# First attention layer rewritten: values in two array halves, denominators by a selecting product, layer norm inside the turn

**Profile.** How to read it: one execution, slowest core, us unless ns; L and a number is a source line. 1 busy time by engine, 2 the same in 40 slices (tenths; PEclk the granted TensorE clock), 3 DMA queues, 4 the chain that set the end, 5 groups by cost and what they waited for, 6 DMA issues and landing times.

```text
span 2015.5 us, 76372 instructions
## 1 busy us (share of the span) xinstructions
PE 1861.2 (92%) x32736; PEld 1382.0 (69%) x32736; DVE 1461.9 (73%) x2569; ACT 1123.1 (56%) x1294; POOL 1261.2 (63%) x724
## 2 busy tenths in 40 slices
PE   5999986798999999999999999999999999999984
PEld 4887873466667776767776677776777767777763
DVE  2445445776788787788787878787878777878764
ACT  2333322455566666666666666666666666666651
POOL 0000003867678787778787777877787877787840
PEclk8899987999999999999999999999999999999996
DMA  3000001113322224222242222322221412121310
GB/s 116 1 0 0 0 1 30 50 42 91 84 57 60 58 60 113 60 58 60 59 114 64 54 60 58 106 67 61 57 68 49 129 44 68 50 74 44 78 41 22
DMA packets 70192, 116.29 MB, mean 58 GB/s; under 512 B 18384, under 2 KB 21584, under 8 KB 68560
## 3 DMA queue, kind: packets, MB, share of 16 engines
q1 hardware_dynamic: 70096, 115.20, 21.4%
HBM read 19.72 MB, written 1.05 MB: 10 GB/s over the span
## 4 chain that ended last, share of the span: by engine, by line
PE 60%; issue 10%; POOL 7%; DVE 3%; ACT 3%; POOLq 0%; ACTq 0%; DVEq 0%
PE psum L470 21%; PE psum L349 8%; PE psum L516 7%; PE psum L491 7%; PE psum L528 6%; PE psum L510 5%; POOL t L1061 5%; PE psum L534 3%; ACT v_sb L607 2%; PE psum L482 1%; POOL xs L1033 1%; POOL t L1040 1%; ACT sq L597 0%; DVE prob L920 0%; DVE t L884 0%
## 5 line engine op out<-in xcount | busy, mean ns | idle before, releaser
L470 PE MATMUL psum<-cur,xs 128*128 128x512 f32 x1152 | 568.2, 617 | 25.6 <-ACT v_sb L607 9.0
L1040 POOL TENSOR_TENSOR t<-t 128x1024 f32<-128x1024 f32 x192 | 452.0, 2365 | 8.0 <-DVE t L886 8.0
L1061 POOL TENSOR_TENSOR t<-t,nrm 128x1024 f32<-128x1024 f32 x192 | 363.8, 1917 | 125.3 <-DVE shift L909 125.3
L884 DVE TENSOR_TENSOR t<-psum,rot_l 128x1024 f32<-128x1024 f32 x192 | 233.8, 1218 | 175.2 <-ACT sq L597 146.1
L597 ACT ACTIVATE sq<-psum 128x1024 f32<-128x1024 f32 x192 | 197.3, 1028 | 283.1 <-PE psum L470 283.1
L470 PEld LDWEIGHTS psum<-cur,xs 128*128 128x128 f32 x1152 | 199.3, 193 | 195.4 <-issue 165.2
L1050 POOL TENSOR_TENSOR sums<-sq 128x512 f32<-128x512 f32 x192 | 245.0, 1276 | 130.3 <-ACT sq L597 130.3
L349 PEld LDWEIGHTS psum<-ident,t 128*128 128x128 f32 x1664 | 189.6, 143 | 94.9 <-issue 92.5
L1033 POOL TENSOR_TENSOR xs<-state,one 128x256 f32<-128x256 f32 x48 | 30.2, 630 | 342.5 <-DVE state L857 324.4
L1067 POOL TENSOR_TENSOR prob<-prob,rden 128x1024 f32<-128x1024 f32 x96 | 182.7, 1903 | 93.3 <-DVE rden L930 93.3
L349 PE MATMUL psum<-ident,t 128*128 128x128 f32 x1664 | 211.1, 276 | 31.8 <-POOL t L1061 30.5
(11 more groups left out here) (107 smaller groups left out, 2829.1 us busy)
## 6 DMA issues: line engine op xcount, KB each, us to landing
v<-v_sb SPq DMA_DIRECT2D x576, 128.0 KB, 2.3
v<-v_sb SPq DMA_DIRECT2D x288, 64.0 KB, 2.0
stage<-weights SPq DMA_DIRECT2D x6, 1561.5 KB, 8.7
stage<-weights SPq DMA_DIRECT2D x6, 1024.0 KB, 5.2
out<-x_state SPq DMA_DIRECT2D x2, 512.0 KB, 3.2
stage<-scales SPq DMA_DIRECT2D x6, 128.0 KB, 9.5
cur<-wv SPq DMA_DIRECT2D x1, 512.0 KB, 5.3
cur<-wo SPq DMA_DIRECT2D x1, 512.0 KB, 5.3
```

Of the source, the lines that this page charges most:

```text
L470: last = nc.tensor.matmul(pair[:, c:c + BANK], xs[:, n * P:(n + 1) * P], cur[:, at + c:at + c + BANK], start=True, stop=True)
L884: nc.vector.tensor_tensor(c1, src.rearrange("p (h d) -> p h d", d=HD), own, ALU.mult)
L1040: nc.gpsimd.tensor_tensor(t1[:, t, half, :], t1[:, t, half, :], t2[:, half, :], ALU.add)\
L1061: nc.gpsimd.tensor_tensor(r, r, n, ALU.mult).then_inc(done[name], 1)
```

**Timings so far.**

| | before |
|---|---|
| median of 3 runs | 2006.1 us (2005.8 to 2011.14) |
| the profiled execution's own time | 2017.58 us |
| its span in the profile | 2015.5 us |
| TensorE matmul busy | 1861.2 us, 92% |
| VectorE busy | 1461.9 us, 73% |
| GpSimd busy | 1261.2 us, 63% |
| ScalarE busy | 1123.1 us, 56% |
| mean granted clock of TensorE | 0.967 |

**Task.**

```python
# x: (8, 256, 128);  taylor_exp(q) . taylor_exp(k) = 1 + s/4 + (s/4)^2/2 with s = q . k
q = (x @ Wq.T), k = (x @ Wk.T)   # 16 heads x 16
v = (x @ Wv.T)                   # 16 heads x 64
attn = einsum('bhid,bhjd->bhij', taylor_exp(q), taylor_exp(k)) * tril
y    = einsum('bhij,bhje->bhie', attn, v) / (attn.sum(-1) + EPS)
x1   = layernorm(x + y @ Wo.T)   # result of the first attention
x2   = x1 + ffn(x1)              # six layers, not changed
out  = layernorm(x2)
```

**Patch.**

- Weighted values: the values (64 columns) are now the stationary operand and the weights the moving one, so the result comes out already transposed, two heads in the two column halves of the array. The 16 transposes and the division in front of them are gone.
- Denominators: a product with a 0/1 matrix of 32 columns sums the weights over the keys into rows, four column groups of the array at a time. ScalarE copies them (adding epsilon), VectorE takes the reciprocal, a second 0/1 product spreads them over 128 partitions, and VectorE multiplies ScalarE's copy of the weighted values by them.
- Keys are projected twice with every other head zeroed, queries once, so that scores use 32 rows; six projection matmuls instead of eight.
- Layer norm and the transposition into the state are jobs of the turn; the pipeline is four turns deep instead of three. GpSimd takes the input copy and keeps `x1`.
- Loads: the first sequence and the first weights go first, with semaphores of their own; the first layer's weights go straight to `cur` instead of `stage`, and the four ScalarE copies of them fall away for that layer.

```diff
-L0_JOBS: "- - S0 V0 S1 V1 S2 OT0 OT1 AV0 S3 xT Wo S4 AV1 S5 qT S6 AV2 S7 - kT - AV3"
+PE0_JOBS = [("B0", 6), ("S3", 4), ("B1", 0), ("S4", 2), ("V0", 6), ("S5", 0), ("V1", 4), ("D0", 6), ("S6", 0),
+            ("z", 7), ("S7", 2), ("T", 4), ("W", 5), ("D1", 6), ("D2", 6), ("K", 4), ("D3", 6), ("Q", 2), ("A0", 0),
+            ("S0", 4), ("S1", 6), ("A1", 2), ("S2", 0)]
...
-                            nc.tensor.matmul(ps[:, c:c + HD + 1], pr[:, 0:P], v0[:, 0, h, :], start=True, stop=True)
-                            nc.tensor.matmul(ps[:, BANK + c:BANK + c + HD + 1], pr[:, P:SEQ], v0[:, 0, h, :],
-                                             start=True, stop=False)
-                            last = nc.tensor.matmul(ps[:, BANK + c:BANK + c + HD + 1], pr[:, SEQ:SEQ + P], v0[:, 1, h, :],
-                                                    start=False, stop=True)
-                    elif name == "OT":
-                        last = transposes(ps, [o0[:, k, c * P:(c + 1) * P] for c in range(NPAIR)])
+                    elif kind == "D":
+                        pe.wait_ge(made["p"], upto0(f"p{2 * n + 1}", i))
+                        for keys in range(TPS):
+                            for c in range(4):
+                                r = slice(c * WINDOW, (c + 1) * WINDOW)
+                                w = p0(2 * n + c // 2)[:, c % 2, keys * SEQ:keys * P + SEQ]
+                                last = nc.tensor.matmul(ps[r, keys * P:SEQ], pick_sets[:, n, :], w,
+                                                        start=(n == 0 and keys == 0), stop=(n == 3 and keys == 1),
+                                                        skip_group_check=True)
+                    elif kind == "A":
+                        for c in range(4):
+                            for keys in range(TPS):
+                                for g in range(2):
+                                    h = 8 * n + 2 * c + g
+                                    w = p0(4 * n + 2 * g + c // 2)[:, c % 2, keys * SEQ:keys * P + SEQ]
+                                    last = nc.tensor.matmul(pair[g * HD:(g + 1) * HD, c * SEQ + keys * P:(c + 1) * SEQ],
+                                                            v0[:, keys, h * HD:(h + 1) * HD], w,
+                                                            start=(keys == 0), stop=(keys == 1), skip_group_check=True)
+                    elif kind == "B":
+                        for c in (0, 2, 1, 3):
+                            r = slice(c // 2 * HALF, (c // 2 + 1) * HALF)
+                            last = nc.tensor.matmul(pair[:, c * SEQ:(c + 1) * SEQ], pick_rows[r, n, c % 2, :], rden0[r, :],
                                                     start=True, stop=True)
...
-            for s in range(SEQS):
-                if s >= 2:
-                    pe.wait_ge(state_made, s - 1)
-                transposes(psum[:, s % 2, :], [x1[:, s * TPS + t, :] for t in range(TPS)]).then_inc(turned, 1)
+                    elif kind == "T":
+                        pe.wait_ge(made["ln"], upto(i))
+                        last = transposes(ps, [xn[:, t, :] for t in range(TPS)])
...
+                weights(6)
+                weights(7)
+                transposed()
+                attended()
+                layer_norm()
+                inverses()
+                weights(0)
+                weights(1)
+                weighed(0)
+                weighed(1)
+                weights(2)
+                weights(3)
+                weights(4)
+                weights(5)
...
+            sp.dma_start(x_state[:, 0:TPS, :], x_tiles[:, 0:TPS, :]).then_inc(x_in, 16)
+            sp.dma_start(wq0_sb, wq0).then_inc(wq_in, 16)
+            sp.dma_start(wk0_sb, wk0).then_inc(wq_in, 16)
+            sp.dma_start(pick, c_pick).then_inc(pick_in, 16)
...
+            dve.wait_ge(mask_in, 32)
...
+            dve.wait_ge(pick_in, 16)
```

More of the change, by code:

```diff
@@ L85, with bank_of, __init__, instance @@
 LN_LAG = 2
-def bank_of(job, b):
+def bank_of(job, b, widths):
     name, bank = job
[L91 to L101, removed]
+    return bank <= b < bank + widths[name[:-1] if name[-1].isdigit() else name]
 def upto(i):
     return max(i + 1, 0) if isinstance(i, int) else i + 1
[L109 to L116, removed]
+class Turn:
+    def __init__(self, it):
+        self.it = it
+    def instance(self, name):
+        return self.it - AGE0[name]
+    def on(self, name):
+        i = self.instance(name)
+        return not isinstance(i, int) or 0 <= i < SEQS
+PARTS0 = {"S": 8, "s": 8, "p": 8, "D": 4}
+def series(name):
+    return name[0] if name[0] in PARTS0 and name[1:].isdigit() else name
+def upto0(name, i):
+    if series(name) == name:
+        return upto(i)
+    value = i * PARTS0[name[0]] + (int(name[1:]) + 1)
+    return max(value, 0) if isinstance(value, int) else value
+def first_turns(eng, body):
+    for it in range(TURNS0):
+        body(Turn(it))
+    with eng.Fori(TURNS0, SEQS) as it:
+        body(Turn(it))
+    for it in range(SEQS, SEQS + TURNS0 - 1):
+        body(Turn(it))
 class Step:
@@ L257, in build @@
+        oT0 = oT[:].rearrange("p t c n -> p (t c n)").rearrange("p (m n) -> p m n", n=SEQ)
+        made = {name: sem("first_" + name) for name in dict.fromkeys(map(series, AGE0))}
         done = {name: sem("done_" + name) for name in AGE if name[:2] != "dv"}
@@ new lines, in first_turn, with claim, holder, run @@
+            def first_turn(step):
+                jobs = [job for job in PE0_JOBS if step.on(job[0])]
+                def claim(place):
+                    name, bank = jobs[place]
+                    waited = set()
+                    for b in range(bank, bank + BANKS0[name[:-1] if name[-1].isdigit() else name]):
+                        user, i = holder(place, b)
+                        if user is None or user in waited or (name[0] == user[0] == "D" and name != "D0"):
+                            continue
+                        waited.add(user)
+                        pe.wait_ge(made[series(FREED0[user])], upto0(FREED0[user], i))
+                def holder(place, b):
+                    for user, bank in reversed(jobs[:place]):
+                        if bank_of((user, bank), b, BANKS0):
+                            return user, step.instance(user)
+                    for back in range(1, TURNS0):
+                        for user, bank in reversed(PE0_JOBS):
+                            if bank_of((user, bank), b, BANKS0):
+                                i = step.instance(user) - back
+                                if not isinstance(i, int) or 0 <= i < SEQS:
+                                    return user, i
+                    return None, None
+                def run(place):
+                    name, bank = jobs[place]
+                    kind, n = (name[:-1], int(name[-1])) if name[-1].isdigit() else (name, 0)
+                    claim(place)
+                    i = step.instance(name)
+                    start = isinstance(i, int) and i == 0
+                    ps = banks[:, bank, :]
+                    pair = psum[:, bank // 2, :]
+                    if kind == "z":
+                        pe.wait_ge(made["xc"], upto(i))
+                        if start:
+                            pe.wait_ge(const_in, 16)
+                        last = transposes(ps, [x_cur[:, t, :] for t in range(TPS)])
+                    elif kind == "Q":
+                        pe.wait_ge(made["ez"], upto(i))
+                        if start:
+                            pe.wait_ge(wq_in, 32)
+                        for g in range(2):
+                            last = nc.tensor.matmul(ps[:, g * SEQ:(g + 1) * SEQ], wq0_sb[:, g * P:(g + 1) * P], xT0,
+                                                    start=True, stop=True)
+                    elif kind == "K":
+                        pe.wait_ge(made["ez"], upto(i))
+                        if start:
+                            pe.wait_ge(wq_in, 32)
+                        for v in range(2):
+                            for g in range(2):
+                                c = (2 * v + g) * SEQ
+                                last = nc.tensor.matmul(pair[:, c:c + SEQ], wk0_sb[:, v, g * P:(g + 1) * P], xT0,
+                                                        start=True, stop=True)
+                    elif kind == "V":
+                        pe.wait_ge(made["ez"], upto(i))
+                        if start:
+                            pe.wait_ge(wv_in, 16)
@@ L418, in _ @@
+                    last.then_inc(made[series(name)], 1)
+                for place in range(len(jobs)):
+                    run(place)
+            first_turns(pe, first_turn)
             pe.wait_ge(const_ready, 1)
-            pe.wait_ge(w0_in, 64)
-            sequences(pe, l0_step)
             pe.wait_ge(l0_end, 1)
-            for s in range(SEQS):
-                if s >= 2:
-                    pe.wait_ge(state_made, s - 1)
```

(165 more changed lines are left out.)

252 lines of the change are left out of this document (96 added, 156 removed), and 4 rows, old and new, of the table AGE0.

**Forecast.** TensorE was taken to bound the kernel where the change acts. Turns 28, start 10 and state transposition 6, less 2 for the drain, gave 42 us: 2006 to 1964 us, range 1940 to 1986.

**After the run.** Faster: a run takes 4.4% less time than it did.

| | before | after |
|---|---|---|
| median | 2008.62 us (4 runs, 2005.8 to 2014.29) | 1919.95 us (4 runs, 1918.38 to 1921.12) |
| ratio | | 0.9555, 95% interval 0.953 to 0.958 |
| span of the profiled execution | 2015.5 us | 1918.4 us |
| mean granted clock of TensorE | 0.967 | 0.981 |
| first projection of the six layers begins | 326.05 us | 237.30 us |

In the traces the six layers begin 88.75 us earlier, so the first attention holds the whole difference of the medians.

The account below looks back on a forecast made before the run.

Parts of the forecast that it names:

- eight shorter turns: First attention's steady loop: TensorE work falls about 3.5 us a sequence, 28 us in eight.
- earlier start: Kernel start: small loads first let TensorE project before all constants and inputs land, perhaps 10 us earlier.
- state transposed in the turn: After the first attention: the separate transposition, 317.18 to 324.76 us, leaves about 1.3 us in the turn, saving 6.
- rest of filling and draining: End of the first attention: denominators, reciprocal and spreading before the output product lengthen the drain, returning perhaps 2 us.
- Net about 3.5 us a sequence: TensorE's turn: 11.3 + 2.0 + 1.0 saved, less 5.8 values, 2.9 denominators, 1.9 spreading and 0.25 transposes.
- The transpositions and the projections: TensorE's turn: 16 transposes removed, 1.97 us; two projections fewer, 1.0 us; two transposes added, 0.25 us.
- VectorE, reckoned busy 17 us of 31: Turn: two full products and a reciprocal replace four short divisions; VectorE shouldn't bound, though waits may return a little.
- The overlap of the array's parts: New value and denominator matmuls: overlap cuts values from 11.5 to 5.8 us, denominators to 2.9 us at fourfold overlap.
- The feared other side: Full 128-row matmuls don't overlap: values and denominators take 11.5 us each, a sequence grows 11 us, kernel near 2080 us.
- The separate loop: State transposition after the first attention, 317.18 to 324.76 us, is on the chain; moving it into the turn saves 6 us.

**Why the prediction was wrong in size.**

The forecast was 42 us faster, 1964 us with a range of 1940 to 1986; measured were 88.7 us and 1920 us. The direction was right; the sum was half of what came, because one term was missing altogether, the turn's was too small and the drain's had the wrong sign. The main cause of the outcome is the shorter turn of the first attention, 27.75 instead of 32.7 us, worth 40 us in eight turns; the largest thing that the forecast left out is TensorE's clock, worth 17 us.

The 88.75 us by which the six layers begin earlier divide as follows, each part but the last by a trace:

| part | forecast | measured | from |
|---|---|---|---|
| eight shorter turns | 28 us | 40 us | 32.7 and 27.75 us from one output product to the next |
| earlier start | 10 us | 12.0 us | the changed kernel with the old waits at its start |
| half clock of TensorE gone | none | 17.1 us | the old kernel with 130 columns instead of 65 in its value batches |
| state transposed in the turn | 6 us | 6.6 us | the changed kernel with the loop put back |
| rest of filling and draining | -2 us | about 13 us | what is left, 88.75 - 40 - 12.0 - 17.1 - 6.6 |

Two of these are reckoned and not read off. From the first to the seventh output product there are six turns, which took 199.4 us before and 165.4 after; the other two of the eight turns are spread over filling and draining, so the line between the first and the last row is a matter of counting. And the clock's 17.1 us were measured in the old kernel, not in the new one.

- **The turn.** "Net about 3.5 us a sequence" became 5.0 us. Old batches of weighted values took 11.15 us, the new ones 5.5 (forecast 5.8), denominators 3.0 (2.9), spreading 2.1 (1.9): these terms held, and the product that the change rewrites was worth only 0.5 us with its denominators counted. The transpositions and the projections gave 2.4 us (forecast 2.75). Two terms were missing. First, the forecast kept the old turn's idle time: TensorE waited 0.77 us for masked weights and 0.36 us for divided ones in each turn, and the new order leaves no idle at all, 1.1 us. Second, it took eight score jobs as unchanged: two of them now stand side by side in the queue on different quarters of the array's rows and take 0.88 us together, while one alone takes 0.85, so scores went from 6.9 to 6.0 us. VectorE, reckoned busy 17 us of 31, was busy 16.1 of 27.75 us and didn't bound.
- **The overlap of the array's parts.** The forecast took that matmuls of 128 rows in different column parts of the array overlap, from the six layers' score matmuls, and this came out right. The row it went by was weaker support than it seemed: those matmuls are of 64 rows and 32 columns, and 7.7 us of streams in 1.64 us is 4.7-fold, more than four column groups give alone, so row halves overlapped there too. The new kernel shows it directly: 32 records of 192 columns on average take 2.75 us, against 5.8 one after another at 0.94 ns a column. The Trainium skill, in TensorEngine Tiling (Array Packing), Theoretical Speedup, gives up to twofold for a stationary side of 64 columns and up to fourfold for 32; the trace lies near both, with 2.1-fold and, for the denominators (11.5 against 3.0 us), 3.8-fold; the 2.1 is a hair over twofold, as the 5.8 us are reckoned and not measured. The feared other side, in which streams of 128 rows don't overlap, did not come. With the order of the loops turned so that eight matmuls follow each other on one half, a batch took 4.75 us and the kernel, in its one run, 1954 us, still far ahead of before.
- **The clock.** The step that failed outright: the sum had no term for it. The page before showed TensorE's granted clock at 7 to 9 tenths in slices of the first attention. Closer up it stood at half speed, 1.2 GHz, from 37.4 to 61.4 us with the engine 98% busy, and at 0.54 on average from 286 to 312 us. That the idle start caused the fall was refuted twice: with the late start put back the granted clock of the changed kernel still read 1.00 from 30 us on, and the old kernel with TensorE busy from 2.6 to 16.2 us fell to half clock near 35 us as before. When the old batches streamed 130 columns between their 128-column weight loads instead of 65, with the same loads and no shorter waits in the filling turn, the clock stayed full there, the six layers began 17.1 us earlier (with 1.3 us of an earlier start taken off), and the kernel took 1994.8 instead of 2012.8 us, 0.9924 (0.9901 to 0.9948), though it did more work. In the drain of that kernel the clock still fell twice, behind waits of 2.0 us, so the stream length isn't the whole cause there. The rewrite replaces those batches by streams of 128 and 256 columns, and its granted clock reads 1.00 from the first to the last output product. That this holds for the rewrite by the same cause is inferred; shown is that the old batches lost the clock and that the new kernel has neither them nor the loss.
- **Both ends.** The earlier start was right (12.0 us in the trace, 13.2 us in the median). The separate loop was right in its own length, 6.6 us; the median grew by 16.4 us with it put back, and in the trace the six layers behind it took 8 us longer, with dips of the clock of their own; why stays open. The forecast counted the drain as 2 us longer; the way from the seventh output product to the six layers fell from 50.0 to 25.4 us instead. Most of that lies between the last two output products, 14.8 instead of 30.55 us: before, TensorE still had weighted values of the last sequence to make there and waited 6.5 us in all for VectorE and ScalarE, at a granted clock of 0.68; after, it has only denominators, values and spreading to do, waits 1.3 us and runs at 1.00. The steps that the forecast priced at 2 us (denominators, reciprocal, spreading) are within these 14.8 us. How much of this is the depth of the pipeline alone was not tried.

**What to carry to other kernels.**

Read the granted clock beside the busy time of every stage before the sum is made: a busy TensorE at half clock hides time that a rewrite of its jobs can give back, and neither a warm start nor fewer waits need be the cure. Compare two turns, and take the undisturbed one as the base; then ask of the new order which idle spells of the old turn it keeps. A matmul bound by its weight load can stream more columns for nothing (here 130 in the 0.11 us of 65), and turning the operands round, with neighbours in the queue on different column halves, was worth more here through the transposes, the waits and the clock than through the product itself.

**What the runs showed of the hardware that was not expected.**

- Streaming 130 instead of 65 float32 columns per 128-column weight load left a pass at 0.11 us and a turn at 32.71 us, and kept the granted clock at 1.00 in the filling turn, where it had been 0.50 for 24 us.
- The granted clock doesn't show a slow start. The first eight records of the key projection of the new kernel took 3.6 us (6.33 to 9.91 us), a later turn's 1.92 us, and the granted clock reads 1.00 over both; with TensorE kept busy ahead of them, the old kernel's first sixteen records took 3.72 instead of 6.12 us.
- With two matmuls in a row on each group of 32 columns the denominators still took 0.73 us a batch, as when neighbours differ; with eight in a row on one half of 64 columns a batch went from 2.75 to 4.75 us. The Trainium skill, in TensorE: Matmul & The Clock Gate, "Part 3: Packing small matmuls", lists that a weight load overlaps matmuls under way only where the row group differs; ahead of the list it also lets a load be pulled ahead into the background weight buffer. The trace differs from the list taken by itself, and decides: these loads are of all 128 rows, and in a batch of weighted values they are busy for 2.00 of the 2.75 us while matmuls are busy for all of it (32 loads and 33 matmul records, one of them the end of the job before):

```profile
138.69:141.44 2.75, 2.75 (x33) 2.00 (x32) 1.34 (x1) 0.95 (x2) 0.69 (x2) 1.00 0.00 0
```

- Two score jobs on different quarters of the rows took 0.88 us side by side, one alone 0.85 us.
